# Expert-output scatters that wait by a table of tile counts

### What does this kernel compute?

```python
xf = layernorm(x)                                   # (1250, 768)
gw = top-2 softmax of xf @ Wg + bg                  # over 4 groups
ew = top-4 softmax of xf @ We[g] + be[g]            # over 8 experts of each group
combine = gw[:, :, None] * ew                       # 8 nonzero weights a node
for g in range(4):
    h = gelu(xf @ W1[g] + b1[g])                    # 768 -> 384, for 8 experts
    o = h @ W2[g] + b2[g]                           # 384 -> 768
    y = y + sum over e of o[e] * combine[:, g, e]
return x + y
```

### Which lines change?

The routing makes one more table, before_row: for tile number k, how many tiles belong to experts that end at or before k. Two small matrix products and a few VectorE operations make it. The one semaphore of the scatters becomes two, for even and odd tiles, and a third for the last scatter. A scatter loads its table entry and waits on both semaphores for the scatters of the experts ahead of its own; it doesn't wait for scatters of its own expert, as they write other rows. Beside this, the three semaphores of the loads of gating weights and biases become one, and every user waits for all ten loads. In the diff, n is the number of tiles less one, NT is 10, E is 32, P is 128.

```diff
-        wr_in, br_in, b2_in, b_row_in = sem("q_wr_in"), sem("q_br_in"), sem("q_b2_in"), sem("q_b_row_in")
+        gating_in, b_row_in = sem("q_gating_in"), sem("q_b_row_in")
...
-                act.wait_ge(b2_in, 48)
+                act.wait_ge(gating_in, 16 * (6 + G))
...
-                dve.wait_ge(br_in, 32)
+                dve.wait_ge(gating_in, 16 * (6 + G))
...
+                nc.gpsimd.iota(tile_row_i[:, :], [[1, LIST]], base=-1, channel_multiplier=0).then_inc(consts, 1)
...
+                nc.vector.tensor_copy(tile_row[:, :], tile_row_i[:, :])
+                nc.vector.tensor_scalar(any_row[:, :], tile_row_i[0:1, :], 0.0, None, ALU.is_ge)
...
@@ -1752,6 +1760,8 @@
                 dve.wait_ge(tiles_summed, 1)
                 nc.vector.tensor_copy(s.tiles[:, :], ps_sums[0:1, E:2 * E])
                 then(nc.vector.tensor_scalar(s.starts[:, 0:E], ps_sums[0:1, 0:E], float(LEAD), None, ALU.add))
+                then(nc.vector.tensor_copy(ends[:, :], ps_sums[0:E, 2 * E:2 * E + 1]))
+                nc.vector.tensor_scalar(ended[:, :], tile_row[:, :], ends[:, :], None, ALU.is_ge).then_inc(tiles_made, 1)
                 rest_of_gates(NT - 2)
                 rest_of_weights(0)
                 start = dve.value_load(s.starts[0:1, 1:2], min_val=LEAD, max_val=LIST - NT)
@@ -1762,6 +1772,8 @@
                 start = dve.value_load(s.starts[0:1, 2:3], min_val=LEAD, max_val=LIST - NT)
                 keep(2, start)
                 rest_of_weights(2)
+                dve.wait_ge(tiles_summed, 2)
+                nc.vector.tensor_tensor(s.before_row[:, :], ps_sums[0:1, P:P + LIST], any_row[:, :], ALU.add)
 
             @block.tensor
             def _(pe):
@@ -1795,7 +1807,7 @@
                     if t:
                         pe.wait_ge(logits_kept, t)
                     else:
-                        pe.wait_ge(wr_in, 16 * (1 + G))
+                        pe.wait_ge(gating_in, 16 * (6 + G))
                     for k in range(KD):
                         last = nc.tensor.matmul(ps_l[:, 0:LOGITS], xf_t[:, t % 2, k, :], wr[:, k, :],
                                                 start=(k == 0), stop=(k == KD - 1))
@@ -1849,9 +1861,16 @@
                 turn_gates(NT - 2)
                 list_now(0)
                 pe.wait_ge(tiles_made, 1)
+                nc.tensor.matmul(ps_sums[0:E, 2 * E:2 * E + 1], sum_up[:, 0:E], tiles_b[:, 0:1],
+                                 start=True, stop=False)
+                nc.tensor.matmul(ps_sums[0:E, 2 * E:2 * E + 1], sum_up[:, E:2 * E], tiles_b[:, 0:1],
+                                 start=False, stop=True)
                 nc.tensor.matmul(ps_sums[0:1, 0:2 * E], tiles_b[:, 0:1], sum_up[:, :],
                                  start=True, stop=True).then_inc(tiles_summed, 1)
                 list_now(1)
+                pe.wait_ge(tiles_made, 2)
+                nc.tensor.matmul(ps_sums[0:1, P:P + LIST], tiles_b[:, 0:1], ended[:, :],
+                                 start=True, stop=True).then_inc(tiles_summed, 1)
                 weigh_bias(NT - 2)
                 turn_gates(NT - 1)
                 weigh_bias(NT - 1)
@@ -1921,7 +1940,7 @@
         h_hi_made, h_lo_made, y_summed, y_made = sem("h_hi"), sem("h_lo"), sem("y_summed"), sem("y_made")
         gate_kept, index_set, first_set, to_set, ready = (
             sem("gate_kept"), sem("index_set"), sem("first_set"), sem("to_set"), sem("h_ready"))
-        rows_kept = sem("rows_kept")
+        rows_kept, last_scattered = sem("rows_kept"), sem("last_scattered")
         third_made, third_listed, third_kept = sem("third_made"), sem("third_listed"), sem("third_kept")
 
         def tiles_of(eng, e):
@@ -2018,11 +2037,25 @@
                     return nc.gpsimd.tensor_copy(gate[:, bass.ds(slot, 1), :].rearrange("p o c -> p (o c)"),
                                                  landing[:, w, D:TW])
 
-                def scatter(w):
+                def scatter(w, done):
                     nc.gpsimd.indirect_dma_start(out,
                                                  bass.IndirectOffsetOnAxis(to_index[:, w:w + 1], 0),
                                                  y[:, w, :], None, bounds_check=ROWS - 1,
-                                                 compute_op=ALU.add).then_inc(scattered, 16)
+                                                 compute_op=ALU.add).then_inc(done, 16)
+
+                def load_before(k):
+
+                    before = pool.value_load(s.before_row[0:1, bass.ds(k, 1)], min_val=0, max_val=LIST)
+                    pool.reg_mov(even_done, 16 * ((before + 1) // 2) + 16)
+                    pool.reg_mov(odd_done, 16 * (before // 2) + 16)
+
+                def wait_before():
+
+                    even, odd = pool.snap(even_done), pool.snap(odd_done)
+                    pool.wait_ge(ready, 1)
+                    pool.wait_ge(scattered[0], even)
+                    pool.wait_ge(ready, 1)
+                    pool.wait_ge(scattered[1], odd)
 
                 def add_bias(t, added):
                     nc.gpsimd.indirect_dma_start(out, bass.IndirectOffsetOnAxis(s.node_i[:, t:t + 1], 0),
@@ -2039,9 +2072,9 @@
                     pool.reg_mov(one_on, k + 1)
                     pool.reg_mov(two_on, k + 2)
                     pool.reg_mov(three_on, k + 3)
-                    pool.reg_mov(free, 16 * k)
-                    pool.reg_mov(landed, 16 * k + 16)
+                    pool.reg_mov(free, 16 * (k // 2) + 16)
                     pool.reg_mov(arrived, 16 * k + 48)
+                    load_before(k)
                     next_x, after_x, far_x = pool.snap(one_on), pool.snap(two_on), pool.snap(three_on)
                     pool.wait_ge(ready, 1)
                     pool.wait_ge(gathered, pool.snap(arrived))
@@ -2053,22 +2086,23 @@
                     pool.wait_ge(rows_kept, after_x)
                     pool.wait_ge(index_set, far_x)
                     gather(1 - u)
-                    own, rest = pool.snap(free), pool.snap(landed)
+                    own = pool.snap(free)
                     pool.wait_ge(ready, 1)
-                    pool.wait_ge(scattered, own)
+                    pool.wait_ge(scattered[u], own)
                     next_to_index(k, u).then_inc(to_set, 1)
                     pool.wait_ge(ready, 1)
                     pool.wait_ge(to_set, after_x)
                     pool.wait_ge(y_made, next_x)
-                    pool.wait_ge(scattered, rest)
-                    scatter(u)
+                    wait_before()
+                    scatter(u, scattered[u])
                     pool.reg_add(count, count, 1)
 
                 pool.sem_inc(ready, 1)
                 count = pool.alloc_register("pool_tiles")
                 pool.reg_mov(count, 0)
                 one_on, two_on = pool.alloc_register("one_on"), pool.alloc_register("two_on")
-                free, landed = pool.alloc_register("free"), pool.alloc_register("landed")
+                free = pool.alloc_register("free")
+                even_done, odd_done = pool.alloc_register("even_done"), pool.alloc_register("odd_done")
                 three_on, arrived = pool.alloc_register("three_on"), pool.alloc_register("arrived")
                 pool.wait_ge(gathered, 16)
                 next_index(LEAD + 1).then_inc(index_set, 1)
@@ -2079,8 +2113,8 @@
                 pool.wait_ge(first_set, 1)
                 pool.sem_inc(to_set, 1)
                 pool.sem_inc(y_made, 1)
-                add_bias(NT - 2, s.bias_added[0])
-                add_bias(NT - 1, scattered)
+                for u in range(2):
+                    add_bias(NT - 2 + u, scattered[u])
                 pool.wait_ge(gathered, 32)
                 keep_gates(1, 1).then_inc(gate_kept, 1)
                 next_index(LEAD + 2).then_inc(index_set, 1)
@@ -2089,7 +2123,7 @@
                 gather(0)
                 pool.wait_ge(third_kept, 2)
                 for u in range(2):
-                    pool.wait_ge(s.bias_added[u], 16 * (NT // 2 - u))
+                    pool.wait_ge(s.bias_added[u], 16 * (NT // 2 - 1))
                 begin = pool.value_load(s.starts[0:1, E - 1:E], min_val=LEAD, max_val=LIST - NT)
                 tiles = tiles_of(pool, E - 1)
                 total = pool.alloc_register("all_tiles")
@@ -2106,16 +2140,18 @@
                 n = pool.snap(count)
                 pool.reg_mov(two_on, n + 2)
                 pool.reg_mov(one_on, n + 1)
-                pool.reg_mov(landed, 16 * n + 16)
-                to, made, rest = pool.snap(two_on), pool.snap(one_on), pool.snap(landed)
+                load_before(n)
+                to, made = pool.snap(two_on), pool.snap(one_on)
                 next_to_index(n, 2).then_inc(to_set, 1)
                 pool.wait_ge(ready, 1)
                 pool.wait_ge(to_set, to)
                 pool.wait_ge(y_made, made)
-                pool.wait_ge(scattered, rest)
-                scatter(2)
-                pool.reg_mov(free, 16 * n + 32)
```

(33 more changed lines are left out.)

### What did one profiled run look like?

How to read it: one execution, slowest core, us unless ns; L and a number is a source line. 1 busy time by engine, 2 the same in 40 slices (tenths; PEclk the granted TensorE clock), 3 DMA queues, 4 the chain that set the end, 5 groups by cost and what they waited for, 6 DMA issues and landing times. The chain is left out here.

```text
span 1547.4 us, 30224 instructions
## 1 busy us (share of the span) xinstructions
PE 1367.3 (88%) x7686; PEld 1137.4 (74%) x7687; DVE 1158.1 (75%) x1817; ACT 741.6 (48%) x1175; POOL 493.7 (32%) x554
## 2 busy tenths in 40 slices
PE   6888988878778879799957999999999999999995
PEld 3656656733223339799956899999999999989895
DVE  5479999899999978858886566555565656787782
ACT  3465565255555553412214455444454545665662
POOL 1000000003333410032324445545555545454563
PEclk9999999799999989999977999999999999999998
DMA  4300002041222223144577888877788887999974
GB/s 168 136 10 17 17 14 74 17 176 60 72 93 72 68 59 128 57 124 114 124 206 249 212 231 223 185 182 170 178 210 202 211 203 181 238 282 283 248 163 83
DMA packets 101759, 222.06 MB, mean 144 GB/s; under 512 B 16551, under 2 KB 55719, under 8 KB 101586
## 3 DMA queue, kind: packets, MB, share of 16 engines
q1 hardware_dynamic: 78690, 140.50, 28.3%
q0 software_dynamic: 22240, 78.63, 24.9%
q10 hardware_dynamic: 784, 2.36, 0.4%
HBM read 161.78 MB, written 55.74 MB: 141 GB/s over the span
## 5 line engine op out<-in xcount | busy, mean ns | idle before, releaser
L972 PE MATMUL ps_o<-prob,h_head 128*97 128x512 f32 (+1 forms) x480 | 188.4, 530 | 51.2 <-DVE prob L914 51.2
L2022 POOL DMA_INDIRECT out_nodes<-y,to_index x92 | 153.4, 1667 | 217.4 <-DMA out_nodes<-y,to_index 194.1
L2307 PE MATMUL ps_h<-e_hi,e_xt_hi 128*128 (+1 forms) x546 | 195.7, 359 | 10.4 <-ACT e_xt_hi L2126 6.0
L2292 PE MATMUL ps_y<-e_hi,e_ht_hi 128*128 (+1 forms) x546 | 191.0, 350 | 9.7 <-issue 7.1
L972 PEld LDWEIGHTS ps_o<-prob,h_head 128*97 128x97 f32 x480 | 73.5, 165 | 165.5 <-issue 90.2
L2307 PE MATMUL ps_h<-e_lo,e_xt_hi 128*128 (+1 forms) x546 | 187.3, 343 | 0.0
L2292 PE MATMUL ps_y<-e_hi,e_ht_lo 128*128 (+1 forms) x546 | 183.7, 336 | 0.0
L2292 PE MATMUL ps_y<-e_lo,e_ht_hi 128*128 (+1 forms) x546 | 183.6, 336 | 0.0
L2190 DVE TENSOR_TENSOR e_lo<-raw,e_hi (+1 forms) x189 | 175.6, 953 | 6.2 <-ACT e_hi L2134 5.9
L2143 ACT ACTIVATE y<-ps_y,gate 128x768 f32 (+1 forms) x91 | 82.2, 904 | 170.1 <-PE ps_y L2292 160.4
L2011 POOL DMA_INDIRECT landing<-table,index x93 | 131.3, 1412 | 82.7 <-DVE in_rows L2242 48.1
(11 more groups left out here) (333 smaller groups left out, 3066.0 us busy)
## 6 DMA issues: line engine op xcount, KB each, us to landing
raw<-in_ew SPq DMA_DIRECT2D x192, 384.0 KB
w_room<-rel_dram SPq DMA_DIRECT2D x14, 640.0 KB, 4.7
b_all<-in_eb SPq DMA_DIRECT2D x32, 192.0 KB
al_src<-al_dram SPq DMA_DIRECT2D x1, 5000.0 KB, 14.7
xs<-in_x SPq DMA_DIRECT2D x5, 768.0 KB, 12.8
x_in_t<-in_x SPq DMA_DIRECT2D x10, 384.0 KB, 3.6
out_nodes<-x SPq DMA_DIRECT2D x10, 384.0 KB, 4.1
table<-xf SPq DMA_DIRECT2D x10, 384.0 KB, 2.6
```

Of the source, the lines that this page charges most:

```text
L972: turn = nc.tensor.matmul(ps_o[u][0:C1 + 1, c, 0:WID[c]], h_head[:, u, t, :], prob[:, t % 2, 512 * c:512 * c + WID[c]], start=(t == 0), st ...
L2022: nc.gpsimd.indirect_dma_start(out, bass.IndirectOffsetOnAxis(to_index[:, w:w + 1], 0), y[:, w, :], None, bounds_check=ROWS - 1, compute_o ...
L2292: last = nc.tensor.matmul(ps_y[:, half, 0:HALF], a, b[:, bass.ds(u, 1), at:at + HALF].rearrange("p o d -> p (o d)"), start=(m == 0), stop= ...
L2307: nc.tensor.matmul(ps_h[:, 0:HID], xt_hi[:, c, :], b[:, bass.ds(e % 2, 1), c * HID:(c + 1) * HID] .rearrange("p o m -> p (o m)"), start=(c ...
```

### What were the times without the change?

| | us |
|---|---|
| time, median of 3 (lowest, highest) | 1545.75 (1545.67, 1548.69) |
| span of the profiled execution | 1547.4 |
| TensorE busy | 1367.3 (88%) |
| VectorE busy | 1158.1 (75%) |
| ScalarE busy | 741.6 (48%) |
| GpSimd busy | 493.7 (32%) |
| TensorE busy from 900 to 1547 us | 615.62 of 647.00 |
| chain that ended last, in scatters | 36% of the span |
| scatters (out_nodes<-y,to_index) | x92, mean 1667 ns on GpSimd |
| routing ends, experts begin | near 816 |

### What was expected?

TensorE was taken to bound the expert stage, with the scatter chain beside it. About 6 us removed, against additions of 0.8 us on VectorE and 1 us on GpSimd, gave net -4 us: 1541.5 us, range 1531 to 1553.

### Did it help?

The edit hardly moved the run time (-0.49%).

The changed kernel takes 1542.0 us, median of 8 runs (1538.58 to 1545.03), against 1547.97 us (1545.67 to 1553.34) for the kernel before in the same 8 rounds. The ratio is 0.9951, 95% interval 0.9933 to 0.9968, which is 7.6 us of 1547.97 (the two medians by themselves are 6.0 us apart).

A forecast was written before the change was run, and what follows sets the result against it.

The forecast's parts named there:

- TensorE has the work, and most of the 192.9 us hides behind it: Expert stage: TensorE is 95% busy from 900 us on, hiding most of GpSimd's 192.9 us wait for scatters ahead.
- the wait reaches TensorE only by a held y buffer, through ScalarE, and about 3 of 4.7 us come back: Expert stage: late scatters delay TensorE only by holding y buffers; of ScalarE's 4.7 us scatter wait, perhaps 3 come back.
- half of the 3.8 us in which the down product waited for something unnamed comes back: Expert stage: of the down product's 3.8 us wait for something the profile doesn't name, about 2 us come back.
- 1 us off the tail: End of kernel: the last scatter, starting 2.0 us after its y, starts sooner, taking about 1 us off.
- the additions: Added work: about 0.8 us on VectorE in the routing; on GpSimd 0.5 us a tile, mostly fitting, 1 us in all.
- The way to the other side: Additions cost GpSimd 1 us a tile, so it sets the pace: +18 us, likelier half, 1555 us; slower given 0.25.

### Why was the prediction right on the direction and too small on the size?

The forecast was a net gain of 4 us, to 1541.5 us; measured were 7.6 us (ratio 0.9951, interval 0.9933 to 0.9968) and 1542.0 us. The direction was right. The gain was forecast too small, 4 us being 0.9974 and outside the interval. That the time itself came out within 0.5 us was luck in two ways: the kernel before measured 1547.97 us over 8 runs and not 1545.75, and a gain that the sum left out was partly offset by additions that it priced too low.

**Main cause.** The change is faster because the gathers of coming tiles are issued earlier. GpSimd works in order and was held at almost every scatter until the one ahead had landed: 192.9 us in all, from 860 us on. Its gathers for the coming tiles stand behind that wait, so they came late, and VectorE, in order as well, stood at the copy of the gathered rows for 107.3 us, with the split of h that TensorE's down product needs behind it. After the change these were 72.2 and 22.7 us, and TensorE's own waits fell from 18.1 to 10.0 us. That this is a cause and not a companion is shown by a kernel that kept each scatter behind the one ahead and issued the gathers one tile earlier, with a third landing buffer, the rows copied at the landing and the loop unrolled by six for it: it took 0.9955 of the time before (0.9940 to 0.9970) and had no wait for the rows at all. With all that but the gathers at their old place it took 1.0078, of which 0.78% above the kernel before isn't explained. With the waits of the change set back to all scatters ahead, and all its additions left in, it took 1.0032, and VectorE's wait was 104.7 us.

**Step: TensorE has the work, and most of the 192.9 us hides behind it.** Right. GpSimd waited 120.7 us less for scatters (75.9 of them came back as idle time ahead of scatters with no named releaser, mostly the wait for y), and TensorE got back 8.1.

**Step: the wait reaches TensorE only by a held y buffer, through ScalarE, and about 3 of 4.7 us come back.** Wrong, and it is the step that failed. ScalarE's wait for scatters rose from 4.7 to 73.7 us while the kernel got faster. A third y buffer in the kernel before gained nothing (1.001, 0.999 to 1.003), though it left ScalarE's wait at 14.7 us. The way that mattered, from GpSimd's queue to the gathers and from there to VectorE's queue, was not in the sum, though VectorE's wait of 107.3 us for GpSimd's gate copy could be read in the profile of before.

**Step: half of the 3.8 us in which the down product waited for something unnamed comes back.** Too low: all of it went, and 2.4 us unnamed ahead of the transposes of h too. In one tile that was followed through both timelines the low half of h came from VectorE at 979.27 us, late behind the copy of the rows and the list work that follows it, and the down product began at 979.47 us after an unnamed gap of 0.65 us; in the kernel after the low half came 2.71 us earlier and there was no gap.

**Step: 1 us off the tail.** The last scatter starts 0.84 us sooner after its y, but it takes 1.0 us more from there to the end, so nothing came of it.

**Step: the additions.** VectorE's three operations in the routing were taken as 0.8 us; from the tile counts to the first copy of the expert stage it was 7.46 us (808.50 to 815.96) and is 8.15 (807.31 to 815.46), 0.7 more. GpSimd's added work was taken to cost 1 us in all. With every scatter waiting again for all ahead of it and the additions left in, the kernel was 0.32% slower than before, 5 us (2 to 8), so some 4 us beside the 0.7. If they cost as much in the changed kernel, which was not measured, this term was too small and hid part of a larger gain: the shorter waits alone would be worth 0.81%, 12.5 us.

**The way to the other side**, GpSimd setting the pace at over 7.8 us a tile, didn't happen: the shortest pause ahead of a scatter grew by about 0.2 us, and an interval between scatters of 6.80 us still occurs.

**What stays open.** With the early gathers in place the change still brought 0.9929 (0.9910 to 0.9948), where 0.9955 was had without it; the gap of 0.0026 is hardly more than its uncertainty of 0.0024, so whether there is a second, smaller gain can't be told. Why the kernel with the new buffers and the old place of the gathers was 0.78% slower than before wasn't found, only that its profiled execution lost 7.4 of 7.6 us over the last 30 tiles. There, too, lay 8.5 of the 13.3 us by which the profiled expert stage got shorter with the change; why so much of it lies there wasn't tested.

That a scatter must wait for one that may hold the same rows is stated by the Trainium skill, page "DMA: Bandwidth & Descriptors", section "Rules for kernel authors": an accumulating DMA reads its destination and writes it later, and another write in between is lost. No run here tried to drop that wait. The change keeps it between experts, whose rows can be shared, and drops it within one, whose real rows differ.

### What carries over to other kernels?

A wait in an in-order queue costs by what stands behind it, not by its own length: follow the queue past the wait, here to the next gather, and look for who waits for that. When a waiting engine isn't the bottleneck, its wait can still be taken apart in two ways, by shortening it, or by issuing what others need one step earlier; here each gave about half a per cent (0.9951 and 0.9955), and both together 0.7 (0.9929). Price the additions by a kernel that has all of them and none of the gain: here it was 5 us slower than the kernel before. And compare the control for a change with the kernel before as well: the one here with new buffers and old order was itself 12 us slower.

### What did the runs show of the hardware beside this?

In the kernel before the granted clock fell to 0.83 in two stretches of 10 us, each with or right behind gaps of TensorE (0.97 and 0.63 us near 1399, and 1.42 and 0.63 us near 1465). In the kernel after, with gaps of 0.47 and 0.64 us near 1393, it stayed at 1.00. TensorE from 1390 on, before:

```profile
1390.00:1400.00 10.00, 8.05 (x55) 1.00 0.94 306
1400.00:1410.00 10.00, 9.99 (x52) 0.83 1.01 290
```

The columns are the stretch, its length, TensorE's busy time and matmuls, the granted clock, the DMA share and GB/s. In the second stretch TensorE is busy all the time, and yet it starts fewer matmuls than in the first. Matmuls of one form show the fall inside it:

```profile
1400.27 0.34 PE L2307 MATMUL ps_h<-e_lo,e_xt_hi 128*128 x1
...
1401.30 0.53 PE L2307 MATMUL ps_h<-e_lo,e_xt_hi 128*128 x1
```

They start 0.17 us apart up to 1400.44 us and 0.32 us apart from 1400.66 us on. That the shorter gaps are why the clock held in the kernel after isn't shown, and a gap alone doesn't bring the fall: with a third y buffer TensorE had a gap of 1.7 us ahead of the transposes of h, and the granted clock was 1.00 in every 10 us from 860 to 1530 us.
